# Turned weights' low halves by a TensorE product, the last tile's chain on VectorE, and a new order of the instruction streams

### What is the reference?

```python
mod = (silu(c) @ wmod).reshape(8, 6, 1, 256)      # sa, ca, ga, sb, cb, gb; |ga|, |gb| at least 0.25
h = layernorm(x) * (1 + ca) + sa
q, k, v = heads(h @ w_qkv.T + b_qkv)              # 16 heads of 16
q = softmax(q, axis=-1) / 4;  k = softmax(k, axis=-2)
x = x + ga * ((q @ (k.T @ v)) @ w_proj.T + b_proj)
h = layernorm(x) * (1 + cb) + sb
gate, y = fp4(h) @ fp4(w_gate).T, fp4(h) @ fp4(w_up).T     # 256 -> 704
x = x + gb * (fp4(silu(gate) * y) @ fp4(w_down).T)         # 704 -> 256
```

### What does the change do?

Three parts. First, for the eleven banks: TensorE multiplies the high half by a negative identity and adds it to the open PSUM bank, and ScalarE copies the bank to the low half; VectorE's subtractions go, and the key unit goes from VectorE to GpSimd. Second, for the very last tile VectorE does the scaling, the scaling back and the sum into the output that GpSimd did; three `keep_busy` calls are put in the last batch's TensorE stream. Third, the calls of all five streams, and the loads, are put in another order in prologue, loop and tail.

```diff
+        neg_ident = sb("neg_ident", [P, P], F32R)
@@ GpSimd
+            def key_units():
+                pool.wait_ge(bias_loaded, 16 * 4)
+                pool.tensor_scalar(key_unit[:, :], bias_k[:, :], 1.0, 0.0, ALU.add, ALU.add).then_inc(unit_made, 1)
+                pool.wait_ge(unit_made, 1)
+                pool.tensor_tensor(key_unit[:, :], key_unit[:, :], bias_k[:, :], ALU.subtract).then_inc(unit_made, 1)
@@ ScalarE
+            def negative_identity():
+                act.wait_ge(ident_made, 2)
+                act.activation(neg_ident[:, :], ident[:, :], ACT.Copy, scale=-1.0).then_inc(neg_made, 1)
+            def gu_low(f):
+                dst, bank = gu_home(wgu_l, f)
+                act.wait_ge(wgu_rest, f + 1)
+                act.activation(dst, bank, ACT.Copy).then_inc(wgu_lo, 1)
...
@@ VectorE
-            def gu_low(f):
-                (dst, bank), (hi, _) = gu_home(wgu_l, f), gu_home(wgu_h, f)
-                dve.wait_ge(wgu_hi, f + 1)
-                dve.tensor_tensor(dst, bank, hi, ALU.subtract).then_inc(wgu_lo, 1)
...
+            def h_scaled_last():
+                t = (T - 1) % 2
+                dve.wait_ge(h_inv, T * B)
+                dve.tensor_tensor(blocks(ffn[:, t, Y, :]), h_pad[:, t, :, 0:BLOCK], per_block(hinv[:, t, :]), ALU.mult
+                                  ).then_inc(last_y, 1)
+            def h_dequant_last():
...
+            def finish_last():
...
@@ TensorE
+            def turn_open(dst, src, start, stop):
+                return pe.matmul(dst, src, ident[:, :], start=start, stop=stop, is_transpose=True)
...
+            def gate_up_rest(f):
+                hi, bank = gu_home(wgu_h, f)
+                pe.wait_ge(wgu_hi, f + 1)
+                pe.matmul(bank, neg_ident[:, :], hi, start=False, stop=True, skip_group_check=True).then_inc(wgu_rest, 1)
...
@@ the loop's TensorE stream (one of the reordered streams)
             def step(b):
                 m, a, n = b + 1, b + 2, b + 3
+                keys_values(m)
                 gate_up(b, 3, 0)
                 turn_hidden(b, 0, 0)
                 turn_hidden(b, 0, 1)
-                keys_values(m)
                 gate_up(b, 3, 1)
...
                 keys(a, 1)
+                after_hidden(0, b, 2)
+                turn_hidden(b, 3, 0)
                 down(b, 2)
                 turn_hidden(b, 3, 1)
-                turn_hidden(b, 3, 0)
...
@@ the tail's TensorE stream
             gate_up(B - 1, 3, 2)
-            down(B - 2, 3)
+            keep_busy(3)
             turn_hidden(B - 1, 1, 0)
-            after_hidden(1, B - 1, 0)
             turn_hidden(B - 1, 1, 1)
             down(B - 1, 0)
+            after_hidden(0, B - 1, 1)
+            keep_busy(5)
...
             down(B - 1, 2)
+            keep_busy(1)
             down(B - 1, 3)
```

More of the change, by code:

```diff
@@ L236, in adaln_block, with is_last @@
         dve_passed, act_passed, sp_passed = sem("dve_passed"), sem("act_passed"), sem("sp_passed")
+        def is_last(b, t):
+            return isinstance(b, int) and (b, t) == (B - 1, T - 1)
         def step_on(eng, passed):
@@ L336, in store @@
             def store(b, t):
-                sp.wait_ge(out_done, T * b + t + 1)
+                if is_last(b, t):
+                    sp.wait_ge(last_out, 1)
+                else:
+                    sp.wait_ge(out_done, T * b + t + 1)
                 step_on(sp, sp_passed)
@@ L553, in _ @@
             power1(0)
+            w_scaled(0)
             w_dequant_scale(0)
-            w_scaled(0)
             w_scaled(1)
             w_dequant(0)
+            w_scaled(2)
+            q_sub(0, 0)
             w_dequant_scale(1)
+            key_units()
             modulation_gates()
-            q_sub(0, 0)
+            q_sub(0, 1)
+            w_dequant_scale(2)
             power1(1)
-            w_dequant_scale(2)
+            q_norm(0, 0)
+            q_norm(0, 1)
+            w_dequant_scale(3)
             w_dequant(1)
[L564 to L567, removed]
             residual(0)
+            w_scaled(3)
             w_dequant(2)
-            w_scaled(3)
             power2(0, 0)
-            w_dequant_scale(3)
             power2(0, 1)
@@ L653, in _ @@
             modulate(B - 2, 1)
+            finish(B - 3, 1)
             q_sub(B - 1, 0)
-            finish(B - 3, 1)
-            finish(B - 3, 2)
[L657 to L662, removed]
+            x_dequant(B - 2, 1)
+            q_norm(B - 1, 0)
+            q_sub(B - 1, 1)
+            h_scaled(B - 2, 0)
+            residual(B - 1)
+            finish(B - 3, 2)
             finish(B - 3, 3)
             h_dequant(B - 2, 0)
+            h_scaled(B - 2, 1)
+            q_norm(B - 1, 1)
             power2(B - 1, 0)
@@ L675, in _ @@
             modulate(B - 1, 1)
+            finish(B - 2, 0)
             x_dequant(B - 1, 1)
-            finish(B - 2, 0)
+            finish(B - 2, 1)
             h_scaled(B - 1, 0)
@@ L772, in q_turned @@
             def q_turned(a, p):
+                if isinstance(a, int) and a == 0:
+                    act.wait_ge(rows_made, 2)
                 act.wait_ge(qT_ps, 2 * a + p + 1)
@@ L802, in h_magnitude @@
             def h_magnitude(b, t):
-                act.wait_ge(h_y, T * b + t + 1)
+                if is_last(b, t):
+                    act.wait_ge(last_y, 1)
+                else:
+                    act.wait_ge(h_y, T * b + t + 1)
                 act.activation(ffn[:, t % 2, MAG, :], ffn[:, t % 2, Y, :], ACT.Abs, scale=MAGIC).then_inc(h_abs, 1)
@@ L858, in wd_turned, with w_low, wd_low @@
                 ins.then_inc(wd_hi, 1)
+            def negative_identity():
+                act.wait_ge(ident_made, 2)
+                act.activation(neg_ident[:, :], ident[:, :], ACT.Copy, scale=-1.0).then_inc(neg_made, 1)
+            def w_low(i):
+                dst = (wq_l, None, wk_l)[i]
+                act.wait_ge(wt_rest, 1 + i // 2)
+                act.activation(flat(dst[:, :, :]), weight_banks[2 + i % 2], ACT.Copy).then_inc(wt_lo, 1)
+            def gu_low(f):
+                dst, bank = gu_home(wgu_l, f)
+                act.wait_ge(wgu_rest, f + 1)
+                act.activation(dst, bank, ACT.Copy).then_inc(wgu_lo, 1)
+            def wd_low(i):
+                act.wait_ge(wd_rest, i + 1)
+                if 2 * i + 1 < FULL:
+                    ins = act.activation(flat(wd_l[:, 2 * i:2 * i + 2, :]), ps_d[:, :], ACT.Copy)
+                else:
+                    act.activation(wd_l[:, 2 * i, :], ps_d[:, 0:D], ACT.Copy)
+                    for r0 in (0, REST):
+                        ins = act.activation(wd_l[r0:r0 + REST, FULL, :], ps_d[REST:P, D:2 * D], ACT.Copy)
+                ins.then_inc(wd_done, 1)
+            negative_identity()
             act.wait_ge(eps_ready, 1)
@@ L870, in _ @@
             attention_high(0, 0)
+            w_high(0)
             attention_high(0, 1)
+            w_low(0)
             w_magnitude(0)
@@ L874, in _ @@
             w_high(2)
-            mod_rows(0)
+            w_low(2)
+            act.wait_ge(unit_made, 2)
+            k_exp(0, 0)
             w_magnitude(1)
[L877 to L880, removed]
             k_exp(0, 1)
             w_high(3)
+            mod_rows(0)
+            mod_rows(1)
             k_tokens(0, 0)
@@ L885, in _ @@
             k_tokens(0, 1)
+            variance_1(1)
+            q_exp(0, 1)
+            w_magnitude(2)
             gu_high(0)
             gram_scaled(0)
-            q_exp(0, 1)
             norm_1(1, 0)
@@ L891, in _ @@
             q_turned(0, 0)
-            w_magnitude(2)
+            q_turned(0, 1)
+            gu_low(0)
             attention_input(1, 0)
-            gu_high(1)
-            q_turned(0, 1)
             attention_high(1, 0)
             attention_input(1, 1)
+            attention_high(1, 1)
+            gu_high(1)
+            variance_2(0, 0)
             gu_high(2)
-            attention_high(1, 1)
-            variance_2(0, 0)
+            gu_low(1)
             variance_2(0, 1)
@@ L903, in _ @@
             k_exp(1, 0)
+            k_exp(1, 1)
             norm_2(0, 1)
-            k_exp(1, 1)
+            gu_low(2)
+            k_tokens(1, 0)
             gu_high(3)
+            x_sixfold(0, 0)
+            k_tokens(1, 1)
             gu_high(4)
+            x_magnitude(0, 0)
+            w_magnitude(3)
+            q_exp(1, 0)
+            gu_low(3)
             variance_1(2)
[L909 to L912, removed]
@@ L913, in _ @@
-            x_magnitude(0, 0)
-            x_sixfold(0, 1)
             gram_scaled(1)
-            q_exp(1, 0)
+            x_high(0, 0)
             gu_high(5)
-            x_high(0, 0)
-            norm_1(2, 0)
-            x_magnitude(0, 1)
+            copy_x2(0)
+            gu_low(4)
+            gu_low(5)
             q_exp(1, 1)
             gate_silu(0, 0)
+            x_sixfold(0, 1)
+            x_magnitude(0, 1)
+            norm_1(2, 0)
             norm_1(2, 1)
             q_turned(1, 0)
```

(236 more changed lines are left out.)

370 lines of the change are left out of this document (170 added, 200 removed).

### What did one profiled run look like?

How to read it: one execution, slowest core, us unless ns; L and a number is a source line. 1 busy time by engine, 2 the same in 40 slices (tenths; PEclk the granted TensorE clock), 3 DMA queues, 4 the chain that set the end, 5 groups by cost and what they waited for, 6 DMA issues and landing times.

```text
span 415.9 us, 7475 instructions
## 1 busy us (share of the span) xinstructions
PE 388.5 (93%) x2334; PEld 337.0 (81%) x2334; DVE 360.7 (87%) x662; ACT 248.5 (60%) x500; POOL 273.6 (66%) x260
## 2 busy tenths in 40 slices
PE   7878989999899999999999999999999999869974
PEld 6566778888788998889889888889889888757864
DVE  3788999999989899999989898999899979876981
ACT  2655765784547756686557664775667657543421
POOL 3586976776665776657856777487766585873544
PEclk9999999999999999999999999999999999998998
DMA  7922211020110042002400050002300211000012
GB/s 211 346 70 83 75 51 52 0 65 1 65 51 2 10 129 78 0 0 88 126 0 0 25 182 7 0 0 98 116 2 1 65 50 38 2 2 2 0 52 76
DMA packets 21560, 23.10 MB, mean 56 GB/s; under 512 B 3856, under 2 KB 19736, under 8 KB 21536
## 3 DMA queue, kind: packets, MB, share of 16 engines
q1 hardware_dynamic: 21536, 22.81, 17.2%
HBM read 18.57 MB, written 4.24 MB: 55 GB/s over the span
## 4 chain that ended last, share of the span: by engine, by line
PE 68%; DVE 9%; POOL 8%; issue 6%; SPq 3%; DMA 2%; ACT 2%; POOLq 0%; DVEq 0%
PE ps_t L1706 10%; PE ps_gu L1712 10%; PE ps_gu L1713 9%; PE ps_gu L1714 9%; PE ps_o L1785 5%; PE ps_o L1751 4%; PE ps_d L1826 4%; PE ps_d L1829 3%; PE ps_d L1828 3%; PE ps_o L1712 2%; DMA x_in<-in_L_attn_x 2%; PE ps_o L1713 2%; PE ps_o L1714 2%; DVE hqT_l L1268 2%; PE ps_o L1768 1%
## 5 line engine op out<-in xcount | busy, mean ns | idle before, releaser
L491 POOL TENSOR_TENSOR hq<-ffn,hamax 128x704 f32<-128x704 f32 x32 | 46.6, 1456 | 55.7 <-DVE ffn L1260 55.7
L1712 PE MATMUL ps_gu<-wgu_h,xT_h 128*128 128x512 f32 (+1 forms) x192 | 77.6, 404 | 1.8 <-DVE xT_l L1234 1.8
L1713 PE MATMUL ps_gu<-wgu_l,xT_h 128*128 128x512 f32 (+1 forms) x192 | 72.8, 379 | 0.0
L1714 PE MATMUL ps_gu<-wgu_h,xT_l 128*128 128x512 f32 (+1 forms) x192 | 72.8, 379 | 0.0
L1826 PE MATMUL ps_d<-wd_h,hqT_h 128*128 128x256 f32 x192 | 57.5, 300 | 2.6 <-DVE hqT_l L1268 1.7
L1260 DVE SCALAR_TENSOR_TENSOR ffn<-ffn 128x704 f32<-128x704 f32 x64 | 57.0, 897 | 2.2 <-ACT ffn L804 1.2
L485 POOL TENSOR_TENSOR ffn<-h_pad,hinv 128x704 f32<-128x704 f32 x32 | 45.2, 1415 | 10.7 <-ACT hinv L785 10.3
L1829 PE MATMUL ps_d<-wd_h,hqT_l 128*128 128x256 f32 x160 | 45.2, 283 | 0.0
L1828 PE MATMUL ps_d<-wd_l,hqT_h 128*128 128x256 f32 x160 | 45.2, 282 | 0.0
L1712 PEld LDWEIGHTS ps_gu<-wgu_h,xT_h 128*128 128x128 f32 x192 | 36.6, 191 | 10.2 <-DVE xT_l L1234 1.8
L1714 PEld LDWEIGHTS ps_gu<-wgu_h,xT_l 128*128 128x128 f32 x192 | 36.5, 190 | 5.8
(11 more groups left out here) (179 smaller groups left out, 1058.0 us busy)
## 6 DMA issues: line engine op xcount, KB each, us to landing
x_in<-in_L_attn_x SPq DMA_DIRECT2D x8, 512.0 KB, 3.4
x_res<-in_L_attn_x SPq DMA_DIRECT2D x8, 512.0 KB, 4.3
rep<-mod_rows SPq DMA_DIRECT2D x8, 512.0 KB, 3.8
out<-late SPq DMA_DIRECT2D x32, 128.0 KB, 1.7
late<-in_L_wmod SPq DMA_DIRECT2D x1, 1024.0 KB, 7.1
rep_gb<-mod_rows SPq DMA_DIRECT2D x8, 128.0 KB, 3.4
w_rows<-in_L_attn_w_qkv SPq DMA_DIRECT2D x1, 768.0 KB, 5.8
wd_rows<-in_L_ffn_w_down SPq DMA_DIRECT2D x1, 704.0 KB, 9.1
```

What stands on the lines that cost most here:

```text
L491: pool.tensor_tensor(blocks(hq[:, t % 2, 0:F]), blocks(ffn[:, t % 2, Y, :]), per_block(hamax[:, t % 2, :]), ALU.mult).then_inc(h_hq, 1)
L1712: pe.matmul(dst, lh, rh, start=(i == 0), stop=False)
L1713: pe.matmul(dst, lh, rl, start=False, stop=False)
L1714: last = pe.matmul(dst, ll, rh, start=False, stop=(i == n - 1))
```

### How long did it take before?

| | before |
|---|---|
| median of 3 runs | 415.74 us |
| the profiled execution's own time | 417.67 us |
| its span in the trace | 415.9 us |
| TensorE busy (matmul) | 388.5 us, 93% |
| VectorE busy | 360.7 us, 87% |
| ScalarE busy | 248.5 us, 60% |
| GpSimd busy | 273.6 us, 66% |
| mean granted TensorE clock | 0.992 |

### What did the forecast say?

The prediction took VectorE and TensorE to bound the prologue, TensorE's matmuls the loop, and the last tiles' chain the end. Its sum was 415.7 - 3 (prologue) - 1.5 (last tile) - 2.5 (tail) = 408.7 us, range 401.5 to 415.

### What happened to the run time?

The edit cost 1.4% of the run time.

The changed kernel takes 420.91 us (median of 4 runs, 418.93 to 425.12) against 415.21 us: a ratio of 1.0143, 95% interval 1.0105 to 1.0181. It is slower, and outside the range that was forecast. Run once more it had a ratio of 1.013 (1.0086 to 1.0175). The profiled execution is the fastest of the first four: its own time is 418.93 us, its span 417.2 us. The profiled execution before (417.67 us) is slower than all four timed runs of its kernel, so the two spans differ by 1.3 us where the medians differ by 5.7.

What follows compares the result with a forecast made beforehand.

Steps and rivals of the forecast that it cites:

- TensorE's idle time in the prologue shrinks by 4 to 6 us, less 2.6 for the added products: 3 us.: Prologue, 20 to 110 us: relieving VectorE of about 7 us cuts TensorE's 7.5 us idle, a net gain of 3 us.
- A low half needs one handoff more, but VectorE no longer stands between.: Prologue: each low half takes an added product and a ScalarE copy instead of VectorE's subtraction; no separate size given.
- The loop's new order counts as nothing, since only 1.3 us are idle there.: Loop, 110 to 360 us: TensorE is busy 248.7 of 250 us with unchanged matmuls, so reordering gains nothing.
- Scaling and scaling back of the last tile fall from 1.39 to about 0.89 us, the last sum gets shorter: 1.5 us.: Tail, last tile: moving scaling, scaling back and the sum from GpSimd to VectorE saves about 1.5 us together.
- The new order and the fillers take 2.5 us off the tail.: Tail, after 384.5 us: reordering and filler products recover 2.5 us of TensorE's 8.3 us idle and its lower clock's cost.
- The strongest way to a slower kernel: Loop and prologue: TensorE waits 1.5 us more per pass, low-half handoffs eat the prologue's gain; about 418 us; slower 0.12.

### Why was the prediction wrong?

The forecast was 408.7 us; the change takes 420.9, 1.4% more than before. The main cause is the place of the key unit in GpSimd's in-order stream. The key unit is a small factor that ScalarE's exponential of the keys reads; the change moves it from VectorE to GpSimd, and the prediction put that move at nothing without a reason. It takes 0.44 us of GpSimd's time, but stands behind a wait of 6.12 us and five operations; ScalarE's exponential waits 9.3 us for it, and TensorE stops for 4.2 us. With that one call moved up, and nothing else, the kernel took 414.78 us: the ratio to before goes from 1.0143 to 0.9968, some 7 us. In the traces 5.5 us of it are there when the loop begins (an execution of the changed kernel near its median against one with the call moved up). Even so the kernel stays some 6 us above the forecast: the prologue gave under 1 us where 3 were counted, the tail lost 2 where 4 were counted as a gain, and the loop gave 2.2 where nothing was counted.

Point by point:

- **TensorE's idle time in the prologue shrinks by 4 to 6 us, less 2.6 for the added products: 3 us.** This step failed. VectorE's busy time from 20 to 110 us did fall, from 84.4 to 75.8 us, which is even more than the 7 us counted, yet TensorE's stayed at 82.5 us, so its 7.5 us of idle time did not shrink: the wait for the key unit took what the relief gave. With the key unit early the idle time was 4.5 us, a shrinking of 2.9 where 4 to 6 were counted, and eleven more instructions were done, which at the counted 2.6 us use up nearly all of it. As changed, the first batch of the loop came 4.07 us later than before in the profiled executions; with the key unit early it came 0.71 us sooner. The prologue of before with the loop and tail of the change took 415.16 us, the new prologue with the key unit early 414.78 on the same chip. So the relief of VectorE, the eleven added products and the new order of the prologue are worth under 1 us together. Which wait sets the prologue's length then was not tried.
- **A low half needs one handoff more, but VectorE no longer stands between.** Half right. ScalarE stands between in its place. In the old order, with only the low halves moved, the kernel took 423.9 us, a ratio of 1.0194; the longest stop of TensorE in its prologue, 3.1 us, is for a copy that stands behind other work on ScalarE. In the new order, with the key unit early, no such loss is left.
- **The loop's new order counts as nothing, since only 1.3 us are idle there.** Wrong in the good direction: the stretch from batch 1 to batch 5 went from 181.73 to 179.50 us, 0.56 us a pass. TensorE's 99% busy share is one of overlapping matmul records (0.40 us long, 0.24 us apart), so time can be won where hardly any idle time is shown.
- **Scaling and scaling back of the last tile fall from 1.39 to about 0.89 us, the last sum gets shorter: 1.5 us.** Right for the operations: both products take 0.88 us on VectorE, the sum 0.43 us instead of 0.72. The last batch, from its first SiLU to the end, takes 35.4 us instead of 36.6. How much of that is these three operations wasn't tried: the order and the filler products changed in the same batch, and the clock after 384.5 us rose from 0.94 to 1.00.
- **The new order and the fillers take 2.5 us off the tail.** Wrong: the tail as a whole costs about 2 us. With the tail of before behind the early key unit the kernel took 412.32 us, a ratio of 0.9921 against 0.9968. The traces put the loss between the first SiLU of batch 5 and that of batch 7, a stretch that takes 85.57 to 87.54 us with the new tail and 83.20 to 84.90 with the old one. One stop of TensorE there grew from 0.87 to 2.37 us, and the runs of the new tail have lower mean clocks; which of these makes the 2 us was not tried, and the cause stays open.
- **The strongest way to a slower kernel** was named as waits in the loop and the longer handoff of the low halves, for 418 us. The direction came true and neither place was right: the loop got faster, and the wait was for the key unit.

The account in ratios: the key unit's place +1.8%, the new tail +0.5%, and the rest, by the run with both undone, -0.8%. These are steps from one run's ratio to the next, so they come to the measured 1.4% by construction; the 0.5% is the least certain of them.

One thing looked like a cause and wasn't: the clock behind the stop. With filler products in the stop the clock stayed at 1.00 from 25 to 35 us, and the kernel took 420.39 us beside 420.69. What was late was the chain through ScalarE and GpSimd, and a faster TensorE waited 1.84 us for GpSimd further on. The Trainium skill ("TensorE: Matmul & The Clock Gate", section Terms) estimates the penalty of a throttled stretch as its time times the share of the clock that is withheld; by that, 5 us at 0.50 would cost 2.5 us, an estimate with the page's rule. The runs here give 0.3 us, which is within their spread.

### What carries over to other kernels?

When an operation moves to another engine, cost its place in that engine's stream before its duration: ask when the engine gets there, what it waits for ahead of it, and who stands behind the result. A high busy share says which engine to relieve only if its queue, and not a chain of handoffs, sets the end; the waits around the first consumers tell which. Milestones, one event of each batch in both traces, show in a minute where a reordered kernel wins and loses, and reorderings of separate stages are best timed separately.

### What did the runs show of the hardware that was not expected?

In the 5 us behind a stop of 4.1 us in the prologue TensorE's granted clock was 0.50 (1.2 GHz) in one execution; behind the same stop of 4.2 us in another it was 0.69 in the mean. In the tail it was 0.66 in the mean of ten microseconds behind a stop of 2.4 us. With the first stop filled by products of an identity with itself it stayed at 1.00 (2.4 GHz) there.

A low clock need not show in the time. In both profiled executions with the key unit early the clock was 0.66 from 10 to 15 us, where it was 1.00 in the kernel before, and the loop still began sooner (111.97 and 112.43 us against 112.68). With the old tail, on the other hand, the runs with the higher mean clock are the shorter ones; whether the clock makes that difference was not tried.
